# Relative-bias images in a four-layer fused network: zeroed in pieces over three half layers, c loaded at the second tail's end, biases in swapped rooms and completed on GpSimd

## The chip, the cores and the metric

One Trainium2 chip, one core. The metric is the device time of one execution in microseconds (us). TensorE (PE) multiplies matrices, VectorE (DVE) and ScalarE (ACT) work elementwise on its results in PSUM, GpSimd (POOL) works elementwise on SBUF alone, and SyncE (SP) issues most transfers (DMA). Each engine runs its own instructions in order and waits on semaphores for the others.

## The reference

Four images of 224x224 and four texts of 512 tokens become B = 4 sequences of S = 768 tokens with D = 192 features. Four stages follow, each added to its input. Cut to what matters:

```python
# stage 1: four layers, H = 12 heads of 16, two attentions averaged
s1 = 1.0 - einsum(c, c) / (|c| |c|') + eye;  p1 = softmax(s1)
s2 = einsum(q, k) * scale;                   p2 = softmax(s2)
ctx = (0.5 * p1 + 0.5 * p2) @ v
x = layer_norm(ctx @ Wo + bo + x);  x = layer_norm(gelu(x @ Wi + bi) @ Wo2 + bo2 + x)
# stage 2: h + layer_norm(Wo(W2(relu(W1 x))))
# stage 3: attention with a clipped relative position term
rel_pos = clip(s - t, -16, 16) + 16
scores = (q @ k.T + einsum(q, rel_pos_emb[rel_pos])) * scale
out = softmax(scores) @ v @ out_w.T + out_b
# stage 4: eight experts, top 2 of them for each token, with a capacity
```

## The kernel before

Three blocks run one after the other: `embed` (to about 73 us), `layers` (stages 1 to 3, to about 4998 us) and `experts`. Only `layers` changes.

`layers` works on two sequences at a time, A and B, in two slots. Its program is a list of phases: P, and then twice A0, three times (B, A), B3, AT, BT; at the end Z. In each phase one slot is in attention and the other slot does its "dense" work: projections, norms, the feed-forward part, and the loads and stores between. A phase of kind A0, A, B or B3 is a half layer: attention of one layer for one sequence. AT and BT are the tails, the attention of stage 3 with the relative term. The phases after P thus run through twice, once for sequences 0 and 1 and once for 2 and 3; the dense work that finishes a sequence in the first A0, and the one that begins a sequence in the last BT, handle dummies.

Attention runs in score units: two heads, 128 keys, 384 queries; TensorE multiplies scores (L906), ScalarE takes the exponential (L1108), TensorE multiplies by the values (L920). A half layer has 144 units, six runs of 12 for the cosine attention of c and the same for q and k; a tail has 72. Row maxima for q and k come from jobs of their own: a matmul (L937), in tails a second one that adds the relative bias window (L944), and VectorE's maximum (L1262 in tails, L1265 elsewhere). A group of four heads needs 48 jobs; then its negative maxima go to DRAM (MD, in tails RD) and come back as additional rows of AQ (`bias_rows`), and the group's first unit waits for them. A tail has 38 steps ahead of its first unit, with 64 jobs in the last 32 of them; these steps are called its opening.

The order of every engine is written by one planner (`Stream.ordered`): a phase has steps (units and jobs), dense items that are spread over the steps up to `DENSE_END` (a `gap` is a distance in steps), and fixed items at given steps, negative ones in the phase before. The same list is given to all engines; each takes its own events in that order. What an engine has to do for an event that waits, holds up all its later events. GpSimd's events are the norms' inverse roots (`ln_r`), additions of a bias row (`addb`, ahead of VectorE's residual adds), and the splits of q and k into two fp16 parts. SP's are the stores, the loads of q and k (`ldq`), of c (`ldc`), of the windows (`win`) and so on.

The relative biases: for each token the 33 scores against the embedding are written to a DRAM image XD (L1612), whose other entries are zero; read back with a skewed pattern, the image gives for each head six windows of 128x192. Beyond the windows the bias is constant, and VectorE completes the window (`fix_window`, L1234) from a mask and a value for each row, six instructions a head. XD must be zero first: ScalarE issues twelve transfers at its first event after phase P, with DW0 as the source of zeros. Two rooms hold windows of four heads each: DW0, and DW1, which lies in CLR, the room of c. Heads 0 to 3 and 8 to 11 use DW0, heads 4 to 7 use DW1. In a second tail the next c is being made by the dense work, and its loads are placed among it (`pre_items(..., loads=True)`).

Of the kernel before, what the change touches and what calls it, by code (L numbers as in the profile page):

```python
# [8 lines left out]
F32 = mybir.dt.float32  # L9
# [87 lines left out]
def norm_items(stage, shifted, space=0.6):  # L97

    for pair in range(3):
        yield from (item(0, "ln_s", stage, pair), gap(space))  # L100
    yield from (item(0, "ln_a", stage), item(0, "ln_r", stage), gap(3.2))
    for pair in range(3):
        yield from (item(0, "ln_g", stage, pair), gap(space))
    if shifted:
        for pair in range(3):
            yield from (item(0, "ln_h", stage, pair), gap(space))
# [165 lines left out]
FIX_AT = {32: 2, 56: 3, 96: 4, 104: 5}  # L272
# [75 lines left out]
class Use:  # L348
# [11 lines left out]
FIX = [(n, "fix", h) for h, n in enumerate((0, 0, 3, 5))]  # L360
ORDER = {
    "P": ((), [*start_items(0), *pre_items(0, 0, True, False)], []),
    "A0": (layer_steps(), [*tail_post_items(1, False), *start_items(1), *pre_items(1, 2, True, True)], LOADS),
# [4 lines left out]
           [(-14, "win", 0), (-14, "win", 1), *[(-8 + n, *fix) for n, *fix in FIX], *LOADS]),  # L368
    "BT": (tail_steps(), [*tail_post_items(0, True), *start_items(0), *pre_items(0, 2, True, False)],
           [(-10, "win", 1), (0, "ldq", 0), (0, "win", 0), *LOADS[1:], *[(5 + n, *fix) for n, *fix in FIX]]),  # L370
# [33 lines left out]
class Stream:  # L404
# [42 lines left out]
    def ordered(self):  # L447
# [4 lines left out]
        for i, phase in enumerate(PHASES):  # L452
# [6 lines left out]
            for c, what in dense:  # L459
                if c is None:  # L460
                    x += what
                else:
                    place[max(int(x), 0)].append((i, *what))
                    x += c / rate
            for n, *what in fixed:
# [46 lines left out]
    def consumer(self, name, x):  # L512
        if name == "xt":
# [7 lines left out]
               "ln_a": (("lnv_dve", 1),), "ln_r": (("lnr_pool", 1),), "fix": (("fix_dve", 1),),  # L521
# [8 lines left out]
    def count(self, i, name, x):  # L530
# [11 lines left out]
        elif name == "split" and x[0] == "q" and x[2] == 0:  # L542
            self.add(i, "ab_dve", 1)
        elif name == "store":
# [182 lines left out]
def layers(nc, a, H0, H1, XF, LG, PDI, MD, RD, XD):  # L727

    with ExitStack() as ctx:
# [11 lines left out]
        NEWTON = sb("NEWTON", [P, 4, 2 * NT, HB], F32)  # L741
        NORM2 = sb("NORM2", [P, 2 * NT, HB], F32)
# [11 lines left out]
        window = lambda h: (DW1 if h // G == 1 else DW0[:])[:, h % G]  # L754
# [63 lines left out]
        XZ = 12  # L818
# [76 lines left out]
        def pe_scores(v, u, kind, g, half, kt, j):  # L895
# [12 lines left out]
            if v.tail:  # L908
                for par in range(2):
                    last = rel_window(v, window(2 * pair + par), kt, half, slot + par) or last  # L910
# [19 lines left out]
        def pe_max(v, i, use):  # L930
# [3 lines left out]
            if v.tail and i % (4 * NT) == 0:  # L934
                v.wait_ge("fix_dve", 2 * pair + 2)
# [3 lines left out]
            if v.tail:  # L939
                k0 = max(qt * P - 32, half * HALF)  # L940
                k1 = min(qt * P - 32 + WIN, (half + 1) * HALF)
                if k1 > k0:
                    x0 = k0 - (qt * P - 32)
                    last = v.eng.matmul(out[:, k0 - half * HALF:k1 - half * HALF], idf[:],  # L944
                                        window(2 * pair + par)[:, qt, x0:x0 + k1 - k0], start=False, stop=True,
# [282 lines left out]
        def fix_window(v, h):  # L1228


            w = window(h)
# [8 lines left out]
        def dve_event(v, event, x):  # L1240
# [26 lines left out]
            elif event == "fix":  # L1267
# [212 lines left out]

        def pool_event(v, event, x):
# [21 lines left out]
            elif event == "split":  # L1503
                pool_split(v, state, *x)
            elif event == "cs":
# [73 lines left out]
        def sp_event(v, event, x):  # L1579
# [7 lines left out]
            elif event == "ldc":  # L1587
                g, = x
                stored = [f"pd_c{m}" for m in range(2) if g != 2 * (1 - m)]
                read = () if v.attn is None else ("sc_ps", 48 if v.tail else 24 * (g + 1))  # L1590
# [7 lines left out]
            elif event == "win":  # L1598
                g, = x
                if g < 2:  # L1600
                    v.wait_ge("sc_ps", {"AT": (-72 * 4, -72), "BT": (0, -24)}[v.kind][g], "xd_w0", 0, "xd_w1", 0, "xd_w2", 0)
                else:
                    v.wait_ge("sc_ps", 24)
                for h in range(g * G, (g + 1) * G):
                    src = bass.AP(XD.tensor, v.attn * S * H * XL + h * XL + P - 1,
                                  [[H * XL - 1, P], [P * H * XL, NT], [1, WIN]])
                    v.inc(sp.dma_start(window(h), src), f"win_in{h}", 16)
# [21 lines left out]
            elif event == "w_first":  # L1629
                v.wait_ge("vp_dve", 3, "cn_dve", 3, "f_act", 8)  # L1630
                load_first(sp, lambda ins: v.inc(ins, "w_first", 16), v.phase.first)
            elif event == "w_rest":
# [3 lines left out]
        with nc.Block() as block:  # L1636
# [9 lines left out]
            def _(act):  # L1646
# [5 lines left out]
                zeroed = False  # L1652
                for i, event, *x in STREAM.events:
                    if i and not zeroed:
                        zeroed = True
                        for k in range(XZ):
                            act.dma_start(XD.rearrange("s t h x -> (s t h x)").rearrange("(i p x) -> i p x", i=XZ, p=P)[k],
                                          DW0[:].rearrange("p h t x -> p (h t x)")[:, 0:XZW]).then_inc(xd_zero, 16)
# [24 lines left out]
            def _(sp):  # L1683
# [7 lines left out]
                sp.wait_ge(blk_in, 16 * 16)  # L1691
                for i, event, *x in STREAM.events:
# [387 lines left out]
```

## Time and profile before

| what | value |
|---|---|
| runs | 5476.94 us median of 3 (5473.2 to 5484.48) |
| profiled execution | 5469.53 us, of it 5467.7 us from the first to the last instruction |
| granted TensorE clock, mean | 0.908 |
| PE busy | 4566.2 us (84%) |
| DVE busy | 2858.4 us (52%) |
| ACT busy | 2369.8 us (43%) |
| POOL busy | 951.6 us (17%) |

The granted clock is a share of full speed; 0.5 is TensorE's lower level, 1.2 GHz. "Idle before" in a row is the time in which the engine did nothing just ahead of the instruction, with the engine or transfer that ended it. SPq, ACTq and POOLq rows are issues of transfers, not the transfers themselves. Times in rows are from the start of the span.

### The profile page before, as it was taken

The numbers are of one execution on the slowest core, as the hardware profiler recorded it, in microseconds if no ns is written. First come the engines' busy times: TensorE is split into PE (matmuls) and PEld (weight loads), VectorE is DVE, ScalarE is ACT, GpSimd is POOL, SyncE is SP. The second block draws the span as 40 slices with busy tenths as digits, with TensorE's granted clock in tenths as the row PEclk, the third lists the DMA queues.
The fourth block names the chain that finished last, engine by engine and source line by source line (L and its number), as shares of the span: only waits on it lengthen the run. The fifth ranks groups of instructions, "written<-read, shape, count | busy, mean of one in ns | idle before, by whom it ended". The sixth has DMA issues, their size and how long they took to land. (4 is left out here: it accounts for less than half of the span.)

```text
span 5467.7 us, 73023 instructions
## 1 busy us (share of the span) xinstructions
PE 4566.2 (84%) x28170; PEld 1960.0 (36%) x28170; DVE 2858.4 (52%) x7033; ACT 2369.8 (43%) x3133; POOL 951.6 (17%) x1599
## 2 busy tenths in 40 slices
PE   1388899888988889997889889988898899884885
PEld 1123333333333344543333333333333354432553
DVE  2266565565565655453655656556556664542112
ACT  0265656656656532222556565665665413021110
POOL 4120211212202020111112021121220202021111
PEclk9699999999999998877999999999999889686997
DMA  4610202202102031301121030230221302212342
GB/s 135 249 55 19 66 23 65 66 15 72 49 21 83 6 75 39 85 27 46 35 69 49 20 84 7 60 86 1 66 63 28 75 20 53 55 58 72 95 109 72
DMA packets 241375, 324.45 MB, mean 59 GB/s; under 512 B 66263, under 2 KB 220995, under 8 KB 237712
## 3 DMA queue, kind: packets, MB, share of 16 engines
q1 hardware_dynamic: 230080, 279.03, 18.6%
q10 hardware_dynamic: 4816, 31.88, 1.5%
q0 software_dynamic: 6144, 9.02, 0.8%
q8 instruction: 216, 3.54, 0.3%
q14 instruction: 119, 0.97, 0.1%
HBM read 187.38 MB, written 136.84 MB: 59 GB/s over the span
## 5 line engine op out<-in xcount | busy, mean ns | idle before, releaser
L1108 ACT ACTIVATE E<-PS 128x768 f32<-128x768 f32 x2592 | 2027.0, 810 | 1979.1 <-PE PS L906 1449.8
L1265 DVE TENSOR_REDUCE MX<-PS 128x1 f32<-128x384 f32 x2304 | 1186.4, 549 | 599.0 <-PE PS L937 591.3
L920 PE MATMUL PS<-E,VV 128*32 128x384 f32 x10368 | 1154.1, 517 | 1.2 <-ACT E L1108 0.6
L937 PE MATMUL PS<-AK,AQ 64*128 64x384 f16 x2880 | 772.0, 350 | 182.7 <-DVE MX L1265 96.0
L906 PE MATMUL PS<-AQ,AK 64*128 64x384 f16 x2880 | 495.7, 343 | 75.0 <-DMA AQ<-scratch_RD 47.6
L1489 POOL TENSOR_SCALAR NEWTON<-MV 128x6 f32<-128x6 f32 x54 | 12.9, 239 | 2800.7 <-DVE MV L1332 2800.7
L906 PE MATMUL PS<-CLR 64*128 64x384 f16 x2304 | 393.9, 338 | 78.6 <-DMA CLR<-scratch_PDI 66.3
L1262 DVE TENSOR_REDUCE MX<-PS 128x3 f32<-128x384 f32 x576 | 304.0, 553 | 249.5 <-PE PS L944 180.8
L906 PEld LDWEIGHTS PS<-AQ,AK 64*128 64x128 f16 x2880 | 139.1, 94 | 719.4 <-issue 352.4
L937 PEld LDWEIGHTS PS<-AK,AQ 64*128 64x128 f16 x2880 | 235.4, 97 | 405.4 <-DVE MX L1265 183.5
L1286 DVE COPY OS<-PS 128x384 f32<-128x384 f32 x216 | 119.7, 554 | 443.4 <-PE PS L920 441.8
L1000 PE MATMUL PS<-XT,Wi 96*128 96x384 f32 x768 | 325.1, 525 | 24.4 <-DVE F L1307 14.5
L920 PEld LDWEIGHTS PS<-E,VV 128*32 128x32 f32 x10368 | 209.1, 110 | 375.6 <-issue 363.4
L906 PEld LDWEIGHTS PS<-CLR 64*128 64x128 f16 x2304 | 110.9, 93 | 582.0 <-ACT E L1108 267.5
L1475 POOL TENSOR_SCALAR SQT<-F,AB 96x768 f32<-96x768 f32 x84 | 185.3, 2206 | 513.0 <-DVE AB L1444 405.0
L1000 PE MATMUL PS<-XT,Wqkcv 96*96 96x384 f32 x544 | 235.9, 519 | 30.4 <-DVE MX L1265 27.1
L1132 ACT ACTIVATE XT<-PS 96x384 f32<-96x384 f32 x134 | 65.1, 487 | 356.0 <-PE PS L979 354.9
L1873 PE MATMUL PSX<-xgT,w 96*128 96x460 f32 x512 | 205.0, 559 | 17.0 <-ACT xgT L1833 17.0
L989 PE MATMUL PS<-Wqkcv,XT 96*128 96x192 f32 x816 | 195.3, 367 | 13.3 <-DVE MX L1265 5.9
L966 PE MATMUL PS<-idf,OS 128*128 128x128 f32 x648 | 120.6, 297 | 96.1 <-DVE MX L1265 43.5
L1000 PEld LDWEIGHTS PS<-XT,Wi 96*128 96x128 f32 x768 | 122.0, 188 | 145.7 <-issue 68.0
L944 PE MATMUL PS<-DW,idf 128*128 128x160 f32 (+2 forms) x512 | 172.6, 428 | 0.0
(203 smaller groups left out, 4984.6 us busy)
## 6 DMA issues: line engine op xcount, KB each, us to landing
scratch_PDI<-PARTS SPq DMA_DIRECT2D x220, 288.0 KB, 3.9
CLR<-scratch_PDI SPq DMA_DIRECT2D x136, 192.0 KB, 3.6
scratch_XD<-DW ACTq DMA_DIRECT2D x12, 1914.0 KB, 30.8
DW<-scratch_XD SPq DMA_DIRECT2D x32, 576.0 KB, 6.7
AK<-scratch_PDI SPq DMA_DIRECT2D x80, 192.0 KB, 3.5
AQ<-scratch_PDI SPq DMA_DIRECT2D x80, 192.0 KB, 3.8
CLR<-scratch_PDI SPq DMA_DIRECT2D x136, 96.0 KB, 2.5
w<-in_W SPq DMA_DIRECT2D x16, 768.0 KB, 5.7
```

Source lines behind the costliest of these rows:

```text
L906: last = v.eng.matmul(PS[:, slot + par, 0:HALF], keys[rows(par), pair, kt * P:(kt + 1) * P], queries[rows(par), pair, half * HALF:(half + ...
L920: last = v.eng.matmul(PS[32 * j:32 * j + 32, AVB, 0:HALF], VV[:, v.attn, kt, (g * G + j) * (DH + 1):(g * G + j) * (DH + 1) + 32], half_of( ...
L937: last = v.eng.matmul(out, AQ[rows(par), pair, qt * P:(qt + 1) * P], AK[rows(par), pair, half * HALF:(half + 1) * HALF], start=True, stop= ...
L944: last = v.eng.matmul(out[:, k0 - half * HALF:k1 - half * HALF], idf[:], window(2 * pair + par)[:, qt, x0:x0 + k1 - k0], start=False, stop ...
L966: last = v.eng.transpose(PS[:, bank, t * P:(t + 1) * P], OS[:, run % 2, t * P:(t + 1) * P], idf[:])
L989: last = v.eng.matmul(PS[:, bank, (t % 2) * 256:(t % 2) * 256 + D], XT[:, c, t * P:(t + 1) * P], weights[:, c, :], start=(c == 0), stop=(c ...
L1000: last = v.eng.matmul(out, weights[:, c, :], half_of(XT[:, c, :], half), start=(c == 0), stop=(c == 1))
L1108: v.inc(v.eng.activation(halves(exp_tile(u)), src, ACT.Exp, bias=bias, scale=scale), "e_act")
L1262: v.inc(dve.tensor_reduce(MX6[:, qt, h, 3 * half:3 * half + 3], src.rearrange("p (t s) -> p t s", t=3), AX.X, ALU.max), "max_dve")
L1265: v.inc(dve.tensor_reduce(MX[:, half, h * NT + qt:h * NT + qt + 1], src, AX.X, ALU.max), "max_dve")
L1475: v.link(pool.tensor_scalar(spread, ftile(v, o, m), by, None, ALU.mult), "pool_step")
L1873: last = pe.matmul(PS[:, 2 + 2 * (q % 2) + half, 0:CAP], w1[:, u, c, half * HID + jj * P:half * HID + (jj + 1) * P], xgT[:, u % 2, c, :], ...
```

## The change

The zeroing of XD goes from ScalarE to SP: four pieces in each of the phases 2, 3 and 4, at steps 20, 50, 80 and 110. In BT the two rooms are swapped: heads 0 to 3 and 8 to 11 lie in c's room, heads 4 to 7 in DW0; so heads 0 to 3 are loaded at step -10 and heads 4 to 7 at step 0, and c is loaded at step 110, after the last score unit (the wait is now for 72 units). A0 gets five empty steps ahead of its units, and its out-projection starts there, as that of the tails does. Ten of twelve heads of a tail are completed by GpSimd (`pool_fix`), heads 0 to 3 placed 11 (AT) or 7 (BT) steps ahead of the tail, heads 4 to 7 with jobs 8 and 24, heads 10 and 11 with job 97; heads 8 and 9 stay on VectorE. All norms get longer gaps. The diff, without its trivial parts:

```diff
-def norm_items(stage, shifted, space=0.6):
+def norm_items(stage, shifted, space=0.8):
...
-    yield from (item(0, "ln_a", stage), item(0, "ln_r", stage), gap(3.2))
+    yield from (item(0, "ln_a", stage), item(0, "ln_r", stage), gap(4.2))
...
-FIX_AT = {32: 2, 56: 3, 96: 4, 104: 5}
+FIX_AT = {8: 2, 24: 3, 96: 4, 97: 5}
+FIX_DVE = (8, 9)
...
-FIX = [(n, "fix", h) for h, n in enumerate((0, 0, 3, 5))]
+XZ = 12
+FIX = [(0, "fix", h) for h in range(G)]
...
-    "A0": (layer_steps(), [*tail_post_items(1, False), *start_items(1), *pre_items(1, 2, True, True)], LOADS),
+    "A0": ([()] * 5 + layer_steps(), [*tail_post_items(1, True), *start_items(1), *pre_items(1, 2, True, True)], LOADS),
...
-           [(-14, "win", 0), (-14, "win", 1), *[(-8 + n, *fix) for n, *fix in FIX], *LOADS]),
-    "BT": (tail_steps(), [*tail_post_items(0, True), *start_items(0), *pre_items(0, 2, True, False)],
-           [(-10, "win", 1), (0, "ldq", 0), (0, "win", 0), *LOADS[1:], *[(5 + n, *fix) for n, *fix in FIX]]),
+           [(-14, "win", 0), (-14, "win", 1), *[(-11 + n, *fix) for n, *fix in FIX], *LOADS]),
+    "BT": (tail_steps(), [*tail_post_items(0, True), *start_items(0), *pre_items(0, 2, False, False)],
+           [(-10, "win", 0), *[(-7 + n, *fix) for n, *fix in FIX], *LOADS[0:1], (0, "win", 1), *LOADS[1:],
+            *[(110, "ldc", g) for g in range(NG)]]),
...
+            for k in range(XZ // 3 if 2 <= i < 5 else 0):
+                place[20 + 30 * k].append((i, "xz", XZ // 3 * (i - 2) + k))
...
+        BAND = sb("BAND", [P, 2, WIN], F32)
...
-        window = lambda h: (DW1 if h // G == 1 else DW0[:])[:, h % G]
+        def window(v, h):
+            return (DW1 if (h // G == 1) != (v.kind == "BT") else DW0[:])[:, h % G]
...
-                v.wait_ge("fix_dve", 2 * pair + 2)
+                v.wait_ge("fix_dve", 2) if pair == 4 else v.wait_ge("fix_pool", 2 * pair + 2 - 2 * (pair > 4))
...
+        def pool_fix(v, h):
+            pool = v.eng
+            w = window(v, h)
+            v.wait_ge(f"win_in{h}", 16, "bs_dve", 0)
+            for t in range(0, NT, 2):
+                v.link(pool.tensor_tensor(BAND[:], MASK[:].unsqueeze(1).broadcast_to([P, 2, WIN]),
+                                          RE[:, v.attn, t:t + 2, h:h + 1].broadcast_to([P, 2, WIN]), ALU.mult),
+                       "pool_step")
+                ins = pool.tensor_tensor(w[:, t:t + 2], w[:, t:t + 2], BAND[:], ALU.add)
+                if t + 2 < NT:
+                    v.link(ins, "pool_step")
+            v.inc(ins, "fix_pool")
...
+            elif event == "fix" and x[0] not in FIX_DVE:
+                v.wait_ge("fix_pool", x[0] - 2 * (x[0] > FIX_DVE[0]))
+                pool_fix(v, x[0])
...
-                read = () if v.attn is None else ("sc_ps", 48 if v.tail else 24 * (g + 1))
+                read = () if v.attn is None else ("sc_ps", 72 if v.tail else 24 * (g + 1))
...
-                    v.wait_ge("sc_ps", {"AT": (-72 * 4, -72), "BT": (0, -24)}[v.kind][g], "xd_w0", 0, "xd_w1", 0, "xd_w2", 0)
+                    v.wait_ge("sc_ps", {"AT": (-72 * 4, -72), "BT": (-24, 0)}[v.kind][g], "xd_w0", 0, "xd_w1", 0, "xd_w2", 0)
...
+            elif event == "xz":
+                k, = x
+                sp.dma_start(XD.rearrange("s t h x -> (s t h x)").rearrange("(i p x) -> i p x", i=XZ, p=P)[k],
+                             DW0[:].rearrange("p h t x -> p (h t x)")[:, 0:XZW]).then_inc(xd_zero, 16)
...
-                zeroed = False
...
-                    if i and not zeroed:
-                        zeroed = True
-                        for k in range(XZ):
-                            act.dma_start(XD.rearrange("s t h x -> (s t h x)").rearrange("(i p x) -> i p x", i=XZ, p=P)[k],
-                                          DW0[:].rearrange("p h t x -> p (h t x)")[:, 0:XZW]).then_inc(xd_zero, 16)
...
+                sp.wait_ge(const_ready, 1)
```

## Rows read from the trace of the kernel before

**Rows 1.** Busy time by stage; columns are named in the first line of the view.
```profile
core 0: us, PE busy (x) PEld busy (x) DVE busy (x) ACT busy (x) POOL busy (x), PEclk, DMA share, GB/s
...
850.00:1068.60 218.60, 195.60 (x1324) 72.98 (x1322) 129.53 (x312) 127.58 (x166) 39.78 (x66) 0.96 0.15 43
...
1964.00:2074.00 110.00, 91.29 (x355) 55.98 (x355) 73.45 (x185) 8.98 (x9) 8.82 (x31) 0.78 0.24 65
...
2274.70:2373.00 98.30, 84.53 (x275) 48.64 (x276) 64.78 (x170) 3.05 (x7) 6.10 (x28) 0.56 0.25 68
...
2373.00:2599.40 226.40, 194.81 (x1111) 90.94 (x1109) 75.99 (x157) 63.59 (x84) 31.31 (x35) 0.82 0.14 41
```

**Rows 2.** Timeline of the start: start us, us, engine, line, what, idle before it.
```profile
138.64 16.41 ACTq L1657 DMA_DIRECT2D scratch_XD<-DW  x11
...
141.82 1.25 SPq L1545 DMA_DIRECT2D scratch_PDI<-PARTS  x1
...
188.72 5.08 SPq L1532 DMA_DIRECT2D CLR<-scratch_PDI  x4
...
208.53 0.82 PE L906 MATMUL PS<-CLR 64*128 64x384 f16 x4 [66.31 <-DMA CLR<-scratch_PDI]
...
228.13 0.50 PE L937 MATMUL PS<-AK,AQ 64*128 64x384 f16 x1 [9.16 <-DMA AQ<-scratch_PDI]
```

**Rows 3.** Issues of transfers: what, count, KB each, median us to landing.
```profile
scratch_XD<-DW ACTq DMA_DIRECT2D x12, 1914.0 KB, 30.8
...
CLR<-scratch_PDI SPq DMA_DIRECT2D x136, 192.0 KB, 3.6
```

**Rows 4.** List of waits of the whole span: us in total, times, longest.
```profile
PE PS L906 <- DMA AQ<-scratch_RD: 47.6, 2, 24.0
```

**Rows 5.** Timeline of the first second tail, around score unit 48.
```profile
2520.27 1.01 DVE L1278 COPY MT<-PS 24x768 f16<-24x768 f16 x2 [0.55 <-PE PS L954]
...
2529.82 2.53 SPq L1532 DMA_DIRECT2D CLR<-scratch_PDI  x4
...
2548.15 0.56 SPq L1561 DMA_DIRECT2D scratch_RD<-MT  x1
...
2554.13 0.50 PE L906 MATMUL PS<-AQ,AK 64*128 64x384 f16 x2 [23.55 <-DMA AQ<-scratch_RD]
```

**Rows 6.** Busy time by stage, behind that wait.
```profile
2554.00:2566.00 12.00, 11.87 (x48) 6.19 (x48) 1.12 (x2) 1.62 (x2) 0.00 (x0) 0.52 0.10 29
```

**Rows 7.** Timeline of the same tail, around the bias of pair 5.
```profile
2462.35 8.29 DVE L1234 SCALAR_TENSOR_TENSOR DW<-MASK,RE,DW 128x192 f32<-128x192 f32 x12
...
2464.74 2.42 POOL L1475 TENSOR_SCALAR SQT<-F,AB 96x768 f32<-96x768 f32 x1 [0.20 <-POOL PARTS L1479]
...
2471.17 0.50 PE L937 MATMUL PS<-AK,AQ 64*128 64x384 f16 x1 [6.75 <-DVE MX L1262]
```

**Rows 8.** Groups of GpSimd's instructions: shapes, count, busy us, mean ns.
```profile
L1520 POOL TENSOR_TENSOR T<-T,NEWTON 128x384 f32<-128x384 f32 x51 | 46.8, 945 | 1.4
...
L1501 POOL TENSOR_TENSOR XX<-XX,brow 128x384 f32<-128x384 f32 x48 | 46.6, 998 | 0.0
...
L1475 POOL TENSOR_SCALAR SQT<-F,AB 96x768 f32<-96x768 f32 x84 | 185.3, 2206 | 513.0 <-DVE AB L1444 405.0
```

**Rows 9.** Timeline of the first tail's opening.
```profile
1938.26 2.91 POOL L1501 TENSOR_TENSOR XX<-XX,brow 128x384 f32<-128x384 f32 x3
...
1960.33 4.04 DVE L1234 SCALAR_TENSOR_TENSOR DW<-MASK,RE,DW 128x192 f32<-128x192 f32 x12 [2.07 <-DMA DW<-scratch_XD]
...
1969.93 0.90 PE L966 MATMUL PS<-idf,OS 128*128 128x128 f32 x3 [4.81 <-DVE OS L1286]
...
1978.90 0.33 PE L937 MATMUL PS<-AK,AQ 64*128 64x384 f16 x1
...
2065.40 0.50 PE L937 MATMUL PS<-AK,AQ 64*128 64x384 f16 x1 [3.87 <-DVE MX L1262]
```

**Rows 10.** Timeline of the second tail's opening.
```profile
2258.44 3.22 SPq L1607 DMA_DIRECT2D CLR<-scratch_XD  x4
...
2289.74 0.47 PE L937 MATMUL PS<-AK,AQ 64*128 64x384 f16 x1 [4.64 <-issue]
```

More of the change, by code:

```diff
@@ L520 @@
                "ge": (("gelu_act", 1),), "hx": (("hx_dve", 1),), "xx": (("xx_dve", 1),), "bs": (("bs_dve", 1),),
-               "ln_a": (("lnv_dve", 1),), "ln_r": (("lnr_pool", 1),), "fix": (("fix_dve", 1),),
+               "ln_a": (("lnv_dve", 1),), "ln_r": (("lnr_pool", 1),),
                "negmax": (("neg_dve", 1),), "ct": (("chh_act", 1),), "cm": (("cm_pool", 1),),
@@ L543, in count @@
             self.add(i, "ab_dve", 1)
+        elif name == "fix":
+            self.add(i, "fix_dve" if x[0] in FIX_DVE else "fix_pool", 1)
         elif name == "store":
@@ L817, in layers @@
         xd_zero = sem("xd_zero")
-        XZ = 12
         XZW = 2 * S * H * XL // (XZ * P)
@@ L909, in pe_scores @@
                 for par in range(2):
-                    last = rel_window(v, window(2 * pair + par), kt, half, slot + par) or last
+                    last = rel_window(v, window(v, 2 * pair + par), kt, half, slot + par) or last
             v.inc(last, "sc_ps")
@@ L944, in pe_max @@
                     last = v.eng.matmul(out[:, k0 - half * HALF:k1 - half * HALF], idf[:],
-                                        window(2 * pair + par)[:, qt, x0:x0 + k1 - k0], start=False, stop=True,
+                                        window(v, 2 * pair + par)[:, qt, x0:x0 + k1 - k0], start=False, stop=True,
                                         skip_group_check=True)
@@ L1228, in fix_window @@
         def fix_window(v, h):
-            w = window(h)
+            w = window(v, h)
             v.wait_ge(f"win_in{h}", 16)
@@ L1266, in dve_event @@
                           "max_dve")
-            elif event == "fix":
+            elif event == "fix" and x[0] in FIX_DVE:
                 fix_window(v, *x)
@@ L1479, in pool_split @@
                 v.inc(pool.tensor_tensor(low, spread, high, ALU.subtract), "split_pool")
+        def pool_fix(v, h):
+            pool = v.eng
+            w = window(v, h)
+            v.wait_ge(f"win_in{h}", 16, "bs_dve", 0)
[7 more added lines that the diff above has]
+            v.inc(ins, "fix_pool")
         def pool_event(v, event, x):
@@ L1606, in sp_event @@
                                   [[H * XL - 1, P], [P * H * XL, NT], [1, WIN]])
-                    v.inc(sp.dma_start(window(h), src), f"win_in{h}", 16)
+                    v.inc(sp.dma_start(window(v, h), src), f"win_in{h}", 16)
             elif event == "xd":
```

## The prediction

> **What bounds the kernel now.** I read the granted clock and busy time by stage first. In a half layer TensorE is busy 195.6 of 218.6 us and ScalarE 127.6 [rows 1], so TensorE's own work sets the pace there, and nothing that this change takes off VectorE shortens it. The other stages differ. Each of the four tails opens with a stretch of some 100 us (110.0 in the first of the first tails, 98.3 in the first of the second tails) in which ScalarE computes almost no exponential (9.0 and 3.1 us busy) and the granted clock is 0.78 (first tail) or 0.56 (second tail); the second tail's units then run at 0.82 [rows 1]. The list of waits names two long stalls of TensorE outside the experts: 66 us at the start, on the load of c, and 47.6 us in two pieces on the rows AQ<-scratch_RD [rows 2, 4]. The timelines of these places show what stands in front of what.
>
> **The zeroing.** ScalarE issues twelve pieces of 1914 KB from 138.6 us on [rows 2, 3]. The stores of c are issued at 141.82, behind them; SP can issue the first loads of c only at 188.72, when those stores have landed, and TensorE's first scores come at 208.53 after 66.31 us of idling [rows 2]. Without the pieces: four stores of c about 2.5 us to issue (as four c loads take [rows 5]) and 3.6 us to land [rows 3], so 148; four loads the same again, so about 154 with a rest for queueing. That is 208.5 - 154 = 54.5 us. The next stall, 9.16 us until the first AK/AQ rows are there [rows 2], stays at about 8: SP still has the other c stores and twelve c loads to issue ahead of them. On top, the out-projection of the empty first tail (12 transposes and 24 matmuls; in the first tail's opening they stand between 1969.93 and 1978.90 [rows 9], about 6 us of work with 3 of waits) moves into the wait. Sum -62, bounds -50 (the chain of c needs 5 us more, the projection brings nothing) and -68 (all of 66.3 and a little).
>
> The pieces themselves move to SP's queue in three half layers, four in each, at steps 20, 50, 80 and 110. All twelve took at most 138.6 to 208.5, so 5.8 us each. Behind one of them on SP stand a row store of maxima (needed some 15 units, over 20 us, later) or stores and loads of c (needed in the next half layer). I take 0; without that cover it is 12 x 5.8 = +70. SP's new wait for the zeroed tile at the start costs nothing: that tile is set long before SP's first step ends.
>
> **c loaded at the end of the second tail.** In the second tail the first c load waits for 48 score units, and SP waits with it: it is issued at 2529.82, followed by stores and twelve more c loads, and only at 2548.15 by the row store RD, whose data VectorE had ready at 2521.3 [rows 5]. TensorE idles 23.55 us and runs on at half clock (0.52 from 2554 to 2566 [rows 6]). With the c loads at step 110 the RD store leaves at 2521.3; from its issue to the scores that use it took 6 us here (2548.15 to 2554.13 [rows 5]), so the rows are there at 2527.3, before unit 48 wants them at 2530.6. The stall goes in both second tails: -47.6 [rows 4]; the 12 us at half clock would take about 7.5 at full (an L937 matmul takes 0.50 us at the lower level, 1.2 GHz, and 0.33 at the higher, 2.4 GHz [rows 2, 9]), so -4.5 each. Sum -57, bounds -45 (clock unchanged) and -62.
>
> What it costs: c now lands about 6 us after the last score of the second tail (2.53 to issue, 3.6 to land [rows 3, 5]). The next half layer starts with five empty steps that hold the old tail's last products and the out-projection (9 us in the first tail's opening, 1969.93 to 1978.90 [rows 9]), so c is covered, but exponentials start some 10 us later while only about 6 us of TensorE work was taken out of the units. +5, bounds +2 and +10, once. The loads after the last tail delay a 576 KB store by under 1 us.
>
> **Completing the biases on GpSimd.** VectorE does a pair of heads in twelve instructions, 4.04 us [rows 9]. GpSimd gets two instructions where VectorE had two (six per head): a product of two broadcasts and an add, each of 128x384. The nearest rows are 945 ns (one operand broadcast) and 998 ns (sum in place) [rows 8]; with an allowance of 0.08 us for each wait between them, 6.3 us per head, 25 us for the four heads at a tail's start. An upper bound is the row of 2206 ns for twice the columns [rows 8].
>
> Behind these four heads on GpSimd's queue stand the three bias additions of the tail's projection. Now they run tens of microseconds early (1938.26 [rows 9]); VectorE's residual adds wait for them, and the projection's three banks are freed by those adds, so the first maximum waits too. First tail: the first image lands at 1960.33, as now [rows 9]; 25.3 us of GpSimd, 1.0 for the addition (2.91 for three [rows 9]), half a us for VectorE's add: first maximum at about 1987.3 instead of 1978.90, +8.4, though VectorE's 4.81 us delay of the evacuation [rows 9] is gone. TensorE idles 13 us and some eight maxima that ran at full clock run at half: +3.6. Gone is the stall of 3.87 us behind pair 3 [rows 9]. The longer norm gaps leave more steps with maxima alone, as in the second tails' openings with their 0.56 [rows 1]: +2.5; GpSimd's pair 2 meets twelve two-operand VectorE instructions of the norm: +2.5. About +13 in each first tail, +26; bounds 0 and +50.
>
> Second tail: the image now goes to c's room, where a load is issued at 2258.44 already before [rows 10]. GpSimd is done at 2262.5 + 25.3 + 1.0, and the first maximum comes at 2289.5; before it came at 2289.74, after 4.64 us behind VectorE's fix [rows 10]. So nothing is won at the start; inside the opening the waits behind VectorE's fixes go, about -4 each, -8 (0 to -9).
>
> Inside the units pair 5 goes to GpSimd. Before, its VectorE fix took 8.29 us instead of 4.04 while GpSimd split rows (from 2464.74 with a 2.42 us instruction), and TensorE stalled 6.75 us [rows 7]. Now pair 4 on VectorE meets GpSimd's pair 5: combined some 11 us of work, so most of the stall only moves to job 96. -3 per second tail, -6; bounds -25 (no stall, no low clock after it) and +12.
>
> The Trainium skill ("GPSIMD Engine Reference", sections "Performance versus the Vector engine" and "When to use GPSIMD") says that two-input elementwise work belongs on VectorE, GpSimd being about twice as slow. This speaks against the change; by it four heads would take 16 us (estimate, twice VectorE's 8.1), and the first tail would lose nothing at its start. The rows here give three times VectorE's time.
>
> **Norm gaps.** They shift work between steps; in half layers TensorE is the bound either way. In the two last layers a few norm waits shorten: -4, bounds -12 and +12.
>
> **Sum.** -62 - 57 + 5 + 26 - 8 - 6 - 4 = -106 against the profiled execution's 5469.5 us: 5363. The median of the runs is 7.4 us above that execution, so the forecast is 5371.
>
> **The rivals.** (a) *The clock holds in the second tails' openings.* With 0.56 they lie almost wholly at the lower level [rows 1]; at the higher one the 84.5 us busy would fall by about a third, -30 each: 5311. For it: the first long stall could shrink; against it: I find it unchanged. 0.12. (b) *GpSimd is quicker or the additions are not in the way*: first tails lose nothing, 5345. For it: 13 us of TensorE idling is only the difference of two ends; against: the queue order. 0.13. (c) *VectorE and GpSimd exclude each other for whole instructions.* The 8.29 against 4.04 us [rows 7] show that they hinder each other. If each of VectorE's twelve two-operand instructions waits a whole 1.0 us, pair 4 takes 16 us (+9 per second tail) and the first tails' norms 9 more each: +36, 5407. 0.12. The Trainium skill ("SBUF — State Buffer", section "Who interferes with whom") has this as an exclusive lock; the trace's factor of two is less than that. (d) *The start wins half*: another transfer takes the place of the zeroing, or the pieces delay SP: +45, 5416. For it: c is followed by sixteen transfers on one queue; against: step distances. 0.08. (e) *Slower: GpSimd's fix holds every tail's start.* Each of the 24 instructions would have to take 2.3 us, over twice the 0.95 to 1.0 of [rows 8], before four starts cost 4 x 29 us and eat the gain and 11 us more; at 2.4 it is +130, 5501. Only the 2206 ns row, with double the columns, comes near. 0.05. The forecast itself has 0.50.
>
> The range reaches from (a) to just past (d): 5311 to 5420; outside lie (e) and the ends of the unknown terms. A difference under 0.2% (11 us) is about what a measurement of this kernel can't tell from none. Faster 0.93 (all but (e) and a little), same 0.02, slower 0.05.
>
> **What the profile will show.** First scores near 154 us, then a wait of about 8 us on AQ; no wait on AQ<-scratch_RD in the tails; some 10 us without exponentials between the second tail and the half layer after it; in the first tails GpSimd finishing near 26 us after the image landed and TensorE waiting for VectorE's residual adds about 13 us; GpSimd instructions near 1 us. The prediction is wrong if the openings change their clock level, or if GpSimd's instructions are far from 1 us.

## The result and the profile after

The changed kernel takes 5295.68 us (median of four runs, 5284.57 to 5303.39) against 5475.07 for the kernel before beside it (four runs, 5470.41 to 5484.48): ratio 0.9669 [0.9647, 0.9691], or -179 us. The forecast was -106, its range ended at 5311; the time lies below it. The profiled execution has a span of 5282.7 us against 5467.7.

To find the place of the difference, both traces are cut at the last exponential of each phase (ScalarE's timeline). The forecast's terms stand beside the pieces:

| piece | before | after | difference | forecast |
|---|---|---|---|---|
| to the end of the first A0 | 412.0 | 344.5 | -67.5 | -62 |
| twelve half layers A and B | 2624.1 | 2585.4 | -38.7 | -4, with the next |
| both B3 | 480.5 | 475.6 | -4.9 | |
| both first tails AT | 624.0 | 643.7 | +19.7 | +26 |
| both second tails BT | 640.4 | 555.1 | -85.3 | -71 (57, 8 and 6) |
| second A0 | 191.6 | 182.8 | -8.8 | +5 |
| the rest | 495.1 | 495.6 | +0.5 | 0 |

Busy time by stage of the changed kernel: a half layer, a first tail's opening, a second tail's opening, its units, the second A0. They answer to the four rows of [rows 1]; the second A0 was 191.6 us at a clock of 0.96.

```profile
core 0: us, PE busy (x) PEld busy (x) DVE busy (x) ACT busy (x) POOL busy (x), PEclk, DMA share, GB/s
774.80:989.90 215.10, 194.13 (x1324) 72.49 (x1322) 128.28 (x312) 127.76 (x167) 39.71 (x66) 0.98 0.26 83
1873.30:1992.40 119.10, 100.18 (x355) 59.36 (x355) 66.07 (x147) 8.78 (x9) 52.37 (x79) 0.69 0.23 63
2195.40:2284.30 88.90, 76.53 (x268) 42.50 (x269) 52.62 (x122) 2.45 (x7) 43.05 (x69) 0.60 0.27 76
2284.30:2466.20 181.90, 173.94 (x1116) 83.36 (x1114) 73.21 (x145) 63.73 (x85) 42.09 (x47) 0.97 0.13 38
2466.20:2649.00 182.80, 159.57 (x1228) 57.22 (x1228) 116.24 (x285) 118.20 (x163) 36.80 (x63) 0.99 0.27 77
```

The column to read is PEclk. A half layer rose from 0.96 to 0.98 and the second tail's units from 0.82 to 0.97. The openings stay low: the first tail's fell from 0.78 to 0.69, the second's, in which rival (a) had looked for the clock, rose from 0.56 to 0.60. Since the clock has two levels, a mean of 0.96 over 218.6 us is 2 x 0.04 x 218.6 = 17 us at the lower one; 0.98 over 215.1 is 9 (12 in the mean of the twelve half layers after). The clock is not the whole gain: of the 3.2 us by which a half layer got shorter in that mean, TensorE's idle time gave 2.1 (22.97 to 20.83 us) and its busy time, in which the clock counts, 1.1 (195.71 to 194.62). Over the whole span the mean went from 0.908 to 0.924:

```profile
core 0: 5282.7 us, clock 0.924
```

By the same working that is 1006 us at the lower level before and 803 after: 203 us less, each worth up to half a microsecond where TensorE has work.

The start (timeline) and the zeroing's pieces (transfers) of the changed kernel, for [rows 2, 3]:

```profile
144.07 1.11 SPq L1574 DMA_DIRECT2D scratch_PDI<-PARTS  x1
148.33 2.62 SPq L1560 DMA_DIRECT2D CLR<-scratch_PDI  x4
154.15 0.82 PE L917 MATMUL PS<-CLR 64*128 64x384 f16 x4 [5.53 <-DMA CLR<-scratch_PDI]
174.64 0.50 PE L948 MATMUL PS<-AK,AQ 64*128 64x384 f16 x1 [10.82 <-DMA AQ<-scratch_PDI]
```

```profile
scratch_XD<-DW SPq DMA_DIRECT2D x12, 1914.0 KB, 7.9
```

First scores at 154.15 (154 was forecast), then 10.82 us on AQ (8). The pieces land in 7.9 us instead of 30.8, and the three half layers that carry them take 215.2, 215.1 and 215.1 us, as the others.

The first tail's opening, for [rows 9]:

```profile
1869.67 0.83 POOL L1498 TENSOR_TENSOR BAND<-MASK,RE 128x384 f32<-128x384 f32 x1 [23.79 <-DMA DW<-scratch_XD]
1870.58 1.01 POOL L1501 TENSOR_TENSOR DW<-DW,BAND 128x384 f32<-128x384 f32 x1
...
1893.33 2.90 POOL L1526 TENSOR_TENSOR XX<-XX,brow 128x384 f32<-128x384 f32 x3
...
1894.42 0.56 DVE L1310 TENSOR_TENSOR T<-PS,XX 128x384 f32<-128x384 f32 x1 [15.41 <-POOL XX L1526]
...
1895.12 0.48 PE L948 MATMUL PS<-AK,AQ 64*128 64x384 f16 x1 [11.11 <-DVE T L1310]
```

The chain is the one forecast: GpSimd takes 23.7 us for four heads (25.3 forecast), only then adds the bias rows; VectorE waits 15.41 us for that and TensorE 11.11 us for VectorE. The list of waits has no wait on AQ<-scratch_RD any more: the group of the scores that stood behind 47.6 us of it [rows 4] now waits for ScalarE, in 22.5 of its 23.6 us.

```profile
L917 PE MATMUL PS<-AQ,AK 64*128 64x384 f16 x2880 | 483.7, 338 | 23.6 <-ACT E L1119 22.5
```

Pair 5 in the first second tail (timeline), for [rows 7]:

```profile
2352.14 0.83 POOL L1498 TENSOR_TENSOR BAND<-MASK,RE 128x384 f32<-128x384 f32 x1 [14.83 <-DMA CLR<-scratch_XD]
...
2356.49 8.98 DVE L1245 SCALAR_TENSOR_TENSOR CLR<-MASK,RE,CLR 128x192 f32<-128x192 f32 x12
...
2365.58 0.47 PE L948 MATMUL PS<-AK,AQ 64*128 64x384 f16 x1 [5.73 <-issue]
```

As forecast, most of the stall of 6.75 us has only moved, from pair 5 to pair 4: TensorE idles 5.73 us. The profile names no releaser, but TensorE goes on 0.11 us after VectorE's twelve instructions end, which take 8.98 us here and 4.04 alone. Single instructions of that stretch show why: two of VectorE's, each with the GpSimd instruction that it met, and one behind GpSimd's last, which ended at 2363.95.

```profile
2358.09 0.83 POOL L1498 TENSOR_TENSOR BAND<-MASK,RE 128x384 f32<-128x384 f32 x1
2358.15 0.98 DVE L1245 SCALAR_TENSOR_TENSOR CLR<-MASK,RE,CLR 128x192 f32<-128x192 f32 x1
...
2359.00 0.99 POOL L1501 TENSOR_TENSOR CLR<-CLR,BAND 128x384 f32<-128x384 f32 x1
2359.06 1.15 DVE L1245 SCALAR_TENSOR_TENSOR CLR<-MASK,RE,CLR 128x192 f32<-128x192 f32 x1
...
2364.41 0.41 DVE L1245 SCALAR_TENSOR_TENSOR CLR<-MASK,RE,CLR 128x192 f32<-128x192 f32 x1
```

A VectorE instruction that meets one of GpSimd's ends 0.21 to 0.22 us behind it, in all 28 such cases of the four tails; the other 20 take 0.40 to 0.41 us. GpSimd's keep their 0.83 and 0.99. So VectorE does not slow down by a share: each time it waits until the GpSimd instruction has ended, which is the mechanism of rival (c). The Trainium skill ("SBUF — State Buffer", "Who interferes with whom") lets a VectorE instruction with two inputs from this memory contend with a GpSimd instruction that reads there, and calls the contention an exclusive lock; the trace agrees. Rival (c)'s price was too high: eight of the twelve met GpSimd, and these eight took 7.7 us with their own work in it, so twelve would have taken some 11.5 us (estimate), not 16. The factor of two in [rows 7], which the prediction held against the lock, was made of such waits: there two of the twelve met GpSimd instructions of 1.6 us and took 1.8 us each, 2.8 of the 4.25 us that were lost.

### The profile page after: what moved, and what is told of

It is laid out like the page before. It is cut to its first block and busy times, and to the rows that moved or that the text cites. A ratio compares the mean times of both kernels' runs of the same rounds, so it can differ in the third digit from the quotient of the medians.

```text
span 5282.7 us, 73077 instructions
## 1 busy us (share of the span) xinstructions
PE 4527.7 (86%) x28170; PEld 1955.3 (37%) x28170; DVE 2785.5 (53%) x6793; ACT 2369.4 (45%) x3133; POOL 1167.9 (22%) x1839
## 5 line engine op out<-in xcount | busy, mean ns | idle before, releaser
L917 PE MATMUL PS<-AQ,AK 64*128 64x384 f16 x2880 | 483.7, 338 | 23.6 <-ACT E L1119 22.5
L990 PE MATMUL PS<-idf,XX 128*96 128x128 f32 x204 | 40.4, 328 | 129.3 <-DVE XX L1362 109.4
```

The lines of the kernel that those rows point to most:

```text
L917: last = v.eng.matmul(PS[:, slot + par, 0:HALF], keys[rows(par), pair, kt * P:(kt + 1) * P], queries[rows(par), pair, half * HALF:(half + ...
```

## The experiments

"Alone" is one part put into the kernel before, "taken back" one part removed from the changed kernel. Each was run beside the kernel before (medians of 5474.8 to 5485.2), against which its ratio is. Pieces are worked out from each trace as in the table above: mean of the twelve half layers, mean of the two second tails' units, second A0. Two numbers such as 1.0/5.2 are a norm's two gaps in steps, between its pairs and ahead of its second half (0.8/4.2 in the change, 0.6/3.2 before); "early" is the kernel with the additions early. The kernel before differs by up to 10 us between the sets, so a difference between two rows can too; a traced execution lies up to 27 us from its kernel's median (A0 taken back).

| kernel | median us | ratio to before | half layer | BT units | second A0 |
|---|---|---|---|---|---|
| before | 5475.07 | 1 | 218.7 | 222.8 | 191.6 |
| changed | 5295.68 | 0.9669 [0.9647, 0.9691] | 215.5 | 186.0 | 182.8 |
| gaps alone | 5398.37 | 0.9842 [0.9813, 0.9870] | 216.0 | 211.4 | 193.8 |
| gaps taken back | 5339.98 | 0.9751 [0.9720, 0.9782] | 219.5 | 184.8 | 186.8 |
| zeroing alone | 5426.48 | 0.9897 [0.9871, 0.9924] | 218.8 | 222.8 | 192.2 |
| GpSimd taken back | 5290.13 | 0.9649 [0.9626, 0.9673] | 215.6 | 199.2 | 186.2 |
| rooms and c alone | 5411.20 | 0.9878 [0.9861, 0.9894] | 218.6 | 190.8 | 198.4 |
| A0 alone | 5463.93 | 0.9974 [0.9959, 0.9989] | 219.0 | 222.4 | 185.3 |
| A0 taken back | 5343.60 | 0.9745 [0.9719, 0.9772] | 215.5 | 189.9 | 209.5 |
| empty steps taken back | 5325.72 | 0.9723 [0.9707, 0.9739] | 215.9 | 191.2 | 194.6 |
| pair 5 on VectorE | 5305.60 | 0.9675 [0.9648, 0.9701] | 215.7 | 191.8 | 189.2 |
| pair gap taken back | 5341.04 | 0.9763 [0.9741, 0.9786] | 217.8 | 197.4 | 185.3 |
| root gap taken back | 5317.41 | 0.9713 [0.9690, 0.9730] | 216.5 | 189.3 | 183.8 |
| additions early | 5276.42 | 0.9627 [0.9603, 0.9651] | 215.8 | 185.7 | 182.8 |
| gaps 1.0/5.2 | 5264.80 | 0.9611 [0.9588, 0.9634] | 212.5 | 186.6 | 183.4 |
| early, 1.0/5.2 | 5237.09 | 0.9564 [0.9540, 0.9587] | 213.1 | 186.8 | 183.2 |
| early, 1.2/6.2 | 5186.37 | 0.9476 [0.9460, 0.9491] | 209.6 | 190.0 | 183.2 |
| early, 1.4/8.2 | 5172.64 | 0.9436 [0.9415, 0.9457] | 208.4 | 189.6 | 187.7 |

**Norm gaps alone, and taken back.** In the kernel before, and the same lines reversed in the changed one:

```diff
-def norm_items(stage, shifted, space=0.6):
+def norm_items(stage, shifted, space=0.8):
...
-    ... item(0, "ln_r", stage), gap(3.2))
+    ... item(0, "ln_r", stage), gap(4.2))
```

> The kernel before with the longer norm gaps alone (0.8 and 4.2). Theory after the result: a norm leaves TensorE short of work, the granted clock falls to 0.5 and stays there for some microseconds; longer gaps put more score units under a norm, so that the half layers A and B, 218.5 us now, take about 215 as in the changed kernel. Twelve of them, two B3 at -2.5 and something in the two A0: about -48 us, 5427. Rival (what the prediction said): the gaps only shift work between steps, -4 us, 5471, and the shorter half layers of the changed kernel have another cause.

> The changed kernel with the old norm gaps (0.6 and 3.2). Theory: the half layers go back to about 218.5 us, +45 to +50 us, 5343; the tails' openings hardly move. Rival: the half layers stay at 215 and the time within 12 us of the changed kernel's 5296.

Alone they gain 83 us, taken back they cost 44. The traced execution with the gaps alone, the slowest of its four, is 54 us shorter than that of the kernel before: 32 in the half layers, 5 in B3, 26 in the second tails and 3 in the first, against 11 lost in the two A0 and 2 in the rest. The half layers follow the gaps and nothing else: 216.0 and 215.5 with the long ones, 218.7 and 219.5 with the short ones. The rival, which is the prediction's own statement, is refuted. Why, a norm of the kernel before shows (windows of the half layer of [rows 1], 868 to 892):

```profile
868.00:880.00 12.00, 9.86 (x81) 3.18 (x77) 9.38 (x31) 7.47 (x10) 2.83 (x14) 1.00 0.01 2
880.00:886.00 6.00, 2.26 (x9) 0.83 (x10) 6.00 (x17) 1.01 (x2) 0.00 (x0) 0.73 0.00 0
886.00:892.00 6.00, 5.99 (x36) 2.27 (x37) 3.88 (x10) 2.48 (x4) 1.25 (x2) 0.70 0.00 0
```

and the timeline of its middle, VectorE and TensorE:

```profile
880.63 1.39 DVE L1354 SCALAR_TENSOR_TENSOR A<-T,MV,brow 128x192 f32<-128x192 f32 x4
...
881.95 1.01 DVE L1265 TENSOR_REDUCE MX<-PS 128x1 f32<-128x384 f32 x2
...
882.55 0.96 PE L937 MATMUL PS<-AK,AQ 64*128 64x384 f16 x2 [1.28 <-DVE MX L1265]
...
882.88 1.40 DVE L1362 SCALAR_TENSOR_TENSOR A<-A,SD,brow 128x192 f32<-128x192 f32 x4
```

For six microseconds VectorE is busy without a gap (6.00) with the norm's instructions; the maxima queue between them, and TensorE, waiting for VectorE's maxima, works 2.26 us. The clock falls, and the next window runs wholly busy (5.99 of 6) at 0.70. So here VectorE is the bound, twice in each half layer (cut into windows of 20 us, this one has only two under 1.00: 0.83 from 870 and 0.74 from 970, the two norms), though over the whole of it TensorE is busy 195.6 of 218.6 us. The same place with the gaps of 1.2 and 6.2 ("early, 1.2/6.2" in the table):

```profile
782.00:794.00 12.00, 10.30 (x86) 2.89 (x82) 11.60 (x37) 9.18 (x12) 2.82 (x14) 1.00 0.01 3
794.00:800.00 6.00, 5.12 (x33) 1.43 (x33) 5.90 (x18) 2.27 (x4) 0.00 (x0) 0.72 0.00 0
800.00:806.00 6.00, 5.24 (x42) 2.07 (x42) 4.87 (x12) 3.91 (x7) 1.11 (x2) 1.00 0.01 3
```

VectorE is as busy, but with units and maxima between the norm's pieces, TensorE works 5.12 of 6 us, at a clock of 0.72, and is back at full clock in the next window.

In the kernel before the gaps also shorten the stall on AQ<-scratch_RD, from 23.6 and 24.0 us to 8.3 and 8.5 (its list of waits, first second tail), probably because the dense work that the stores of c belong to falls on other steps (not traced):

```profile
PE PS L906 <- DMA AQ<-scratch_RD: 8.3, 1, 8.3
```

That gain is also the rooms': 31 us less of this wait, 23 us less in the units of the two second tails.

**Zeroing alone.** The pieces as in the change, nothing else.

```diff
+            for k in range(XZ // 3 if 2 <= i < 5 else 0):
+                place[20 + 30 * k].append((i, "xz", XZ // 3 * (i - 2) + k))
...
-                        for k in range(XZ):
-                            act.dma_start(...).then_inc(xd_zero, 16)
```

> The kernel before with the zeroing alone moved to SP's queue in three half layers. The prediction's term without the projection: first scores at 154 us instead of 208.5, -54.5, and nothing lost in the three half layers: 5420. Rival: the pieces delay SP in the half layers by up to 5.8 us each (the time of one of them), up to +70 of which some would show in phases 2 to 4 as longer half layers; the gain would then be under 40 us, 5435 or more.

-55 us, and the half layers as before. The rival is refuted.

**GpSimd taken back: all heads on VectorE.**

```diff
-FIX_AT = {8: 2, 24: 3, 96: 4, 97: 5}
-FIX_DVE = (8, 9)
+FIX_AT = {32: 2, 56: 3, 96: 4, 104: 5}
+FIX_DVE = tuple(range(H))
...
-FIX = [(0, "fix", h) for h in range(G)]
+FIX = [(n, "fix", h) for h, n in enumerate((0, 0, 3, 5))]
...
```

(placed from step -8 in AT and -4 in BT)

> The changed kernel with all twelve heads completed on VectorE, at the places of before relative to the load of the image. By the prediction's terms GpSimd's part costs 26 in the first tails' openings and gains 8 and 6 in the second tails: this kernel would be 12 us faster, 5284. By the phases of the two traces the first tails lost 20 and the second tails' openings gained 12, and their units gained 13 more than forecast: within 10 us of 5296. Rival: the second tails' units run at full clock because VectorE is free there; then their units go back by 20 to 30 us in all and the time is 5310 or more.

5290 against 5296, within their intervals: moving ten heads to GpSimd is worth nothing. Two things cancel: the first tails' openings are shorter on VectorE (110.2 and 106.4 us against 119.1 and 116.3), the second tails' units longer (199.2 in both against 182.0 and 189.9). The rival foretold the longer units, but not the openings that pay for them.

**Additions early.** In AT and BT the three additions of the projection's bias row stand ahead of the image's loads, in the phase before.

```diff
-           [(-14, "win", 0), (-14, "win", 1), ...
+           [*[(-14, "addb", "bo", p) for p in range(3)], (-14, "win", 0), (-14, "win", 1), ...
...
-           [(-10, "win", 0), ...
+           [*[(-10, "addb", "out", p) for p in range(3)], (-10, "win", 0), ...
```

> The changed kernel with the three bias additions of the tails' projections placed ahead of the four heads on GpSimd's queue, in the phase before. Theory: VectorE's residual adds then run as soon as TensorE has the projection; TensorE's 11.1 us of idling in the first tail's opening and 5.1 us in the second's go, except for what the first pair's completion leaves (its two heads are ready 12 us after the image): about -8 each in the first tails, -4 each in the second, 5272; more if the granted clock holds in the openings as a consequence. Rival: another wait (image, TensorE's products of the old tail, VectorE's adds) stands right behind it: within 10 us of 5296.

-19 us (the intervals overlap by 0.0004, but each run is below each of the changed kernel): the openings fall by 9.4, 4.1, 7.4 and 8.0. The queue order was the cause of the wait. In the first tails little of it is kept: their units grow by 9.5 and 2.3 us, and 643.7 becomes 642.0; the gain is that of the second tails, 555.1 to 539.4. Why the units grow was not traced. What stands behind it is the load of q and k, with 4.45 us (timeline of this kernel):

```profile
1889.31 0.56 DVE L1309 TENSOR_TENSOR T<-PS,XX 128x384 f32<-128x384 f32 x1 [1.63 <-PE PS L999]
...
1896.33 0.50 PE L947 MATMUL PS<-AK,AQ 64*128 64x384 f16 x1 [4.45 <-DMA AQ<-scratch_PDI]
```

The clock of the first opening rises only from 0.69 to 0.72.

**A0 taken back, its empty steps taken back, A0 alone.** The first edit, in the changed kernel; the second removes only `[()] * 5 +`; the third is the reverse of the first, in the kernel before.

```diff
-    "A0": ([()] * 5 + layer_steps(), [*tail_post_items(1, True), ...
+    "A0": (layer_steps(), [*tail_post_items(1, False), ...
```

> The changed kernel with A0 as before: no empty steps, out-projection among the units. c is then loaded at the end of the second tail without cover. Theory: the projection's 36 matmuls and their copies stand in the units again: the first A0 longer by 10 to 14 us; in the second A0 the wait on c of some 9 us is there either way, and the units take 5 to 9 us more: in all 15 to 23 us slower, 5315. Rival: the A0 gain is due to the gaps or to c alone, and this kernel is within 10 us of 5296.

> The changed kernel without the five empty steps of A0, its out-projection still at the phase's start. A0 as before was 48 us slower in its place, far over the projection's work. Theory: what counts is that the projection no longer stands between the units (36 matmuls less there, and the dense work spread thinner): within 10 us of the changed kernel, 5301. Rival: the empty steps carry it (they cover c and shift the dense work against the units): 5325 to 5344.

> The kernel before with A0 alone as in the change: five empty steps, out-projection ahead of the units (c still loaded among the dense work). Theory 1: A0 gains by itself, about 12 in the first A0 (part of the wait is hidden under the zeroing anyway) and 5 to 15 in the second: -20, 5455. Theory 2: it only makes good what longer gaps cost in the old A0 (8 in the first, 2 in the second): then within 11 us of 5475.

Taken back, A0 costs 48 us, far over the 15 to 23 expected; without the empty steps alone it is 30, the rival's case. Alone A0 gains 13, between its two theories. The second A0 of the four kernels (windows): changed without the A0 edit, without the empty steps, and the kernel before with A0 alone; the changed kernel's own row stands above.

```profile
2516.10:2725.60 209.50, 176.31 (x1228) 59.73 (x1228) 120.45 (x285) 119.25 (x162) 36.67 (x63) 0.89 0.24 67
```

```profile
2486.30:2680.90 194.60, 166.85 (x1228) 59.43 (x1228) 115.04 (x285) 118.51 (x163) 36.93 (x63) 0.93 0.26 72
```

```profile
2584.90:2770.20 185.30, 163.21 (x1228) 59.71 (x1228) 115.44 (x285) 118.13 (x163) 37.09 (x63) 0.96 0.22 63
```

By the clock column, 2 x 0.11 x 209.5 = 46 us at the lower level, then 27, 15, and in the changed kernel 4. Half of each step down (9, 6 and 6 us) stands beside 15, 9 and 3 us of length: the clock is the larger part where A0 is worst. So the edit gains a little by itself (6 us in this phase), and with the longer gaps it keeps A0 from losing: with gaps alone the first A0 had already grown by 8 us. Why the old A0 takes the longer gaps so badly was not taken apart further.

**Pair 5 on VectorE.**

```diff
-FIX_AT = {8: 2, 24: 3, 96: 4, 97: 5}
-FIX_DVE = (8, 9)
+FIX_AT = {8: 2, 24: 3, 96: 4, 104: 5}
+FIX_DVE = (8, 9, 10, 11)
...
```

> The changed kernel with heads 10 and 11 of a tail on VectorE at job 104, as before. The prediction gave GpSimd's pair 5 -3 us per second tail, so this kernel +6. The kernel with all heads on VectorE had second tails' units of 199 us against 182 to 190 in the changed one, so theory: pair 5 is that difference, +10 to +17 in each second tail and some in the first tails, 5296 + 25 = 5321. Rival: pairs 2 to 4 share it, then +12 us or less.

+10 us, the units 191.8 instead of 186.0; the intervals overlap, so the size is not settled. The other 7 us to the 199.2 with all heads on VectorE lie with the pairs before, the rival's case, but only beside the longer gaps: with the old gaps (rooms and c alone) the units take 190.8 with all heads on VectorE.

**Rooms and c alone.** The swapped rooms and their loads, c at step 110, in the kernel before.

```diff
-    "BT": (..., *pre_items(0, 2, True, False)],
-           [(-10, "win", 1), (0, "ldq", 0), (0, "win", 0), *LOADS[1:], *[(5 + n, *fix) for n, *fix in FIX]]),
+    "BT": (..., *pre_items(0, 2, False, False)],
+           [(-10, "win", 0), *[(-4 + n, *fix) for n, *fix in FIX], *LOADS[0:1], (0, "win", 1), *LOADS[1:],
+            *[(110, "ldc", g) for g in range(NG)]]),
...
```

> The kernel before with the swapped rooms and c loaded at the second tail's end alone (old gaps, zeroing on ScalarE, all heads on VectorE, A0 as before). The prediction's term: the stall on the rows AQ<-scratch_RD goes, 28 us in each second tail, and c exposed costs once 5 (up to 10 without the empty steps): -50, 5431. Rival: the stall of 6.7 us behind pair 5 and the half clock behind it stay and hold the second tail's units at about 200 us as in the kernel with all heads on VectorE, and the uncovered c costs the second A0 more than 10: -30 or less, 5451 or more.

-64 us, more than the forecast's 50. The second tails' units fall from 226.4 and 219.1 to 190.7 and 190.9, the openings by 5.3 and 7.0, and the second A0 grows by 6.8 with c uncovered. The stall behind pair 5 is still there, as the rival said, and the clock in the units is 0.91; it holds them at 191 but not at 200. Rooms and c were not run apart.

**Longer gaps still.** In the two norms of a half layer's feed-forward part only, then with the additions early, then 1.2 and 6.2, 1.4 and 8.2.

```diff
-    yield from norm_items("n1", True)
+    longer = () if tail else (1.0, 5.2)
+    yield from norm_items("n1", True, *longer)
...
-    yield from norm_items("n2", True)
+    yield from norm_items("n2", True, *longer)
```

> The changed kernel with still longer gaps (1.0 and 5.2) for the two norms of the half layers' feed-forward part. Theory: the stretches at half clock behind the norms, 10 us in a half layer now and 17 before, shrink again: half layers of 212 to 214 us, 12 times -2: 5272. Rival: the gaps of 4.2 already cover the norm's chain, and the denser rest costs as much as it gains: within 10 us of 5296, or slower.

> The changed kernel with the bias additions early and the gaps of 1.0 and 5.2 in the half layers together. If the two gains add, -20 and -31: 5245. If the clock in the openings takes a part back, 5255 to 5265.

> The same with gaps of 1.2 and 6.2 in the half layers. Theory: the stretches at half clock are nearly gone with 1.0 and 5.2, and the denser rest gives some back: within 12 us of the kernel with 1.0 and 5.2. Rival: each lengthening gave 3 us per half layer so far; the same again gives 36 us less, 5210.

> Bias additions early and gaps of 1.4 and 8.2 in the half layers. With 1.2 and 6.2 a half layer has one stretch of 3.4 us at half clock left; there is little more to win, and the dense work is packed into fewer steps (0.80 us of its matmuls a step instead of 0.71): within 15 us of 5186. Rival: 1 us less per half layer again, 5172 or less.

Half layers of 215.5, 212.5, 209.6 and 208.4: each lengthening gains, the last 1.2 us (of the totals the intervals just miss each other, while single runs overlap: 5157.40 to 5191.14 and 5185.35 to 5193.79). The two edits add, -59 against -19 and -31. All four kernels beat both given kernels, the last two at 0.9476 and 0.9436 of before. Against the expectation, 1.2 and 6.2 gained 51 us over 1.0 and 5.2, not under 12; the rival (36) came nearer.

**One gap at a time**, in the changed kernel: `space` back to 0.6 (the pair gap), or `gap(4.2)` back to 3.2 (the root gap).

> The changed kernel with the gap between pairs back at 0.6, that ahead of the norm's second half left at 4.2. Theory: the chain through GpSimd's inverse root is the long one (some 4 us of GpSimd's small instructions), so this gap carries most: half layers of 215 to 217, 5296 to 5312. Rival: the gaps between pairs carry it (six to nine of them in each norm): half layers of 217 to 218.5, 5325 to 5340.

> The changed kernel with the gap ahead of the norm's second half back at 3.2, those between pairs left at 0.8. Theory as for the other half: this kernel is the slower one, half layers of 217 to 218.5, 5325 to 5340. Rival: 5296 to 5312.

The theory was that the chain through GpSimd's inverse root matters most. It falls: the pair gap taken back costs all of the 44 us, the root gap 22. In the half layers both count (217.8 and 216.5, against 215.5 with both and 219.5 with neither); the rest of the first kernel's loss lies in second tails' units of 197.4 us, which was not traced further.

## Why the prediction was wrong

- **The failed step is "Norm gaps. They shift work between steps; in half layers TensorE is the bound either way."** It gave -4. Half layers and B3 together lost 43.6 us, and taking the gaps back costs 44. The bound was read from a stage's mean busy share; inside the stage VectorE holds TensorE back at the norms, and the clock stays low behind it. [Rows 1] held the sign: 0.96, not 1.00, where 17 us at the lower level cost up to 9 us of every half layer.
- **c at the second tail's end: +5 was wrong in sign for the phase.** The wait on c came as forecast (9.2 us from the last exponential to the next), but the second A0 is 8.8 us shorter with it, at a clock of 0.99 instead of 0.96. With old A0 and old gaps the same edit does cost 6.8. What the sum mis-sized is A0's own edit, "only about 6 us of TensorE work was taken out of the units": with A0 alone the exponentials of the second A0 start 10.6 us late, as forecast, but its units then take 174.7 us instead of 191.4.
- **The zeroing** was right: 154 and 154.15; -54.5 without the projection, -55 measured alone; no cost on SP. The 5.5 us more in the first A0 are A0's edit too: alone it takes 16.4 us off this piece, where the forecast had 7.5, while the gaps alone add 8.4.
- **The stall on AQ<-scratch_RD** was right in kind and a little small: -57 forecast, -64 in the units with rooms alone. The second tails' openings fell by 9.3 and 2.3 (-8 for both forecast), but rooms alone give 12.3 there, with VectorE: they were not GpSimd's merit.
- **GpSimd's heads**: the price per head (5.9 us against 6.3), the queue order and TensorE's idling (11.1 against 13) were right, +19.7 against +26. The +19.7 itself proves little: with edits that leave the first tails alone they take 633.8 (zeroing alone), 634.3 (rooms and c alone) and 640.6 us (A0 alone) against 624.0, one traced execution each. By the kernel with all heads on VectorE the whole part costs 6 us, not to be told from nothing; the forecast had 12. The Trainium skill ("GPSIMD Engine Reference", "Performance versus the Vector engine") has GpSimd about twice as slow; four heads took 23.7 us here against 8.1 on VectorE, near three times, as the prediction's rows had said: VectorE does product and sum in one pass over a head's columns, GpSimd in two.
- **Pair 5**: the stall moved, as said; the term was -6 and pair 5 on VectorE costs 10, which the intervals do not tell apart. Against rival (c) the prediction misread [rows 7]: VectorE does wait until GpSimd's instruction has ended.

Of the forecast's miss against the profiled span (185 against 106), 40 us are the half layers and B3, 14 each the second tails and the second A0, 6 each the first tails and the start. Rival (a) named the granted clock and came out near the time, but in the wrong place: the second tails' openings rose only from 0.56 to 0.60 in the first one and went from 0.56 to 0.55 in the second. Neither sign of being wrong that the prediction named has shown: the openings keep near their clock, and GpSimd's instructions take 0.83 to 1.01 us. Both signs looked at the tails, and the largest miss lay in the half layers.

## What to carry to other kernels

A stage whose mean busy share names one engine as the bound can have pockets of a few microseconds in which another engine's queue sets the pace. Look for a mean clock under 1.00 in such a stage, cut it into short pieces, and find what the bound engine waits for ahead of each fall; spreading that work over more steps took 11.0 us off a half layer here (219.5 to 208.4), half of it in TensorE's idle time (23.0 to 17.6 us) and half in its busy time (196.4 to 190.8). It is not free everywhere: the old A0 lost 8 us to the longer gaps. And what is put ahead on an idle engine's queue is paid by whoever waits for the next thing in that queue.

## What was unexpected of the hardware

A short starvation costs more than itself. In the window above TensorE lost 3.7 of 6 us, and the 6 us behind it, wholly busy, ran at 0.70. Behind the stall on AQ<-scratch_RD in the kernel before, the granted clock was 0.50 for 30.8 us, though TensorE had work again from 2554.13 on (windows before, in and behind it):

```profile
2530.60:2534.80 4.20, 0.00 (x0) 0.00 (x0) 0.00 (x0) 0.04 (x1) 0.00 (x0) 1.00 0.82 204
2534.80:2565.60 30.80, 11.47 (x44) 6.01 (x44) 1.12 (x2) 1.62 (x2) 0.00 (x0) 0.50 0.41 121
2565.60:2599.40 33.80, 33.35 (x254) 15.46 (x253) 2.64 (x8) 17.19 (x22) 0.00 (x0) 1.00 0.00 1
```

Over the eighteen kernels the half layer went from 219.5 to 208.4 us with the same instructions, by their distance alone.
